# Attention step on one core: the last context row joins GpSimd's even fold, and three steps of the order move

## The chip, the cores and the metric

One core of one Trainium2 chip runs the whole program in one launch. The metric is the device time of a run in microseconds (us). Times of a profiled execution are counted from the start of its span. The engines are TensorE (matrix products, PE in the rows; its weight loads PEld), VectorE (DVE), ScalarE (ACT), GpSimd (POOL) and SyncE (SP, which issues most transfers).

## The reference

Input x is 16 x 256 x 2048, the context `ctx_4096` likewise. The stage that the change touches is the first of four:

```
x = x + autocorrelation(layernorm(x), ctx, ctx)
# per head channel, over the 256 times:
qf, kf = fft(q), fft(k)
corr = ifft(qf * conj(kf)).real
w, idx = top_k(corr, 11); w = softmax(w)
out[t] = sum_i w[i] * v[min(idx[i] + t, 255)]
```

Three stages follow: a 2048 x 2048 linear layer with low-rank additions picked by a gate, a channel attention that masks by the top channels of the context, and a router with 64 experts' biases. Each adds to x behind a layer norm. The change leaves them as they are.

## The kernel before, in words

`attention_phase` takes each of the 16 batches in 4 chunks of 512 channels, 64 chunks in all, with all 256 times as 2 tiles of 128 partitions. Fourier transforms are products on TensorE with constant cosine and sine matrices. To halve them, a tile of 256 times is folded first: sum and difference of its two halves, `ce` for the context (slots 0, 1 and 2), `xe` for x, which lies in `c_first`. Keys and values are the same context. Since a value behind the last time is the last row, the values are a series of double length that ends in 256 copies of that row. Of its spectrum, the odd frequencies (`bz`) come from the even sum less twice the last row (`ce` slot 2), and the even frequencies (`by`) are those of the keys, except that frequency 0 has L times the last row more. The keys' own frequency 0 would shift all lags alike and isn't used.

The work is a software pipeline written out by hand. Every engine runs `step(it, k)` for k = 0 to 7 in each of 8 rounds and 9 steps more, and in one step works on several chunks at once: folds of chunk k - 5 (`AFTER_S`), spectra and lags of chunk k - 6 (`AFTER_F`, f), weights of chunk k - 7 (`AFTER_T`, t), the inverse transform of chunk k - 8 (`AFTER_I`, g). What stands in a step's function is the order on that engine, and semaphores tie the engines. In one step:

- GpSimd: `inverse_sums` (L279, even products `prod_e`, then odd `prod_o`, into `zf`), `fold_x` (L305, L306), `split_step` (L332, the low part of the next stage's weights), `spectrum_sum` (L343 twice, `prod_q` into `pf`), `fold_ctx` (L318 even sum into slot 0, L319 difference into slot 1, L322 slot 2 = slot 0 less `vl2`), `token_sums` (L355 to L365, and one transfer for each batch).
- TensorE: spectra of x into `bx`, of keys into `by`, of values into `bz` (helper `folded`, L399), the inverse transform of g into `bu` (L439), eight transposes of the weights `wk` (L450), the lags of f from `pf` into `bx` (L458), and the weights' spectra into `by` and `bz` (L399).
- ScalarE: normalization, `vl2` = twice the last row (L511), copies of the keys' spectrum `by` into `kf` (L570 to L574) and of the values' into `vf`, exponentials for the softmax (L592), copies out of PSUM, and once per batch mean, squares and the root of the variance (L616). Where the function changes between root and exponential, a table load stands.
- VectorE: products with the spectra (L633, L634 for g; L705, L707 for f), the eleven largest lags (L750, L658, L695), the cut weights (L712), joins and sums of the output (L725 to L735), folds of the weights (L741, L742). One operation on one partition (L700) gives frequency 0, which is partition 0 of `kf`, its last row's term, L / 2 times twice the row:

```
dve.wait_ge(k_part, 3 * f + 2)
dve.scalar_tensor_tensor(kf[s][0:1, 0, :], vl2[s][0:1, :], L / 2.0, by[0:1, 0, :], ALU.mult, ALU.add).then_inc(dc_ok, 1)
...
dve.wait_ge(dc_ok, f + 1)
```

TensorE takes the transposes only after `dc_ok`, since both use `by`, and after all four tiles of `wk` are cut (`w_cut`).

Of the kernel before, what the change touches and what calls it, by code (L numbers as in the profile page):

```python
# [68 lines left out]
def attention_phase(nc, x, ctx, xT, dft, x1, x1_squares, wT, w_rows, w_split, w_sums, w_cols, ctx_pairs, x_first, c_first, ident, vl, v_twice, last_squares, x_in2, c_in2, sums_out):  # L69
# [24 lines left out]
    def sem(name):  # L94
        sems.append(nc.alloc_semaphore(name))
        return sems[-1]
    with stack:
# [31 lines left out]
        total, negative = sb("x_total", [P, TT]), sb("minus_mean", [P, TT])  # L129
        parts, var = sb("var_parts", [P, TT, PIECES]), sb("var", [P, TT])  # L130
        std = sb("std", [P, TT])
        rstd = sb("rstd", [P, TT])
        nmr = sb("nmr", [P, TT])
        bx, by, bz, bu = (pb(n, [P, 2, 512]) for n in ("bx", "by", "bz", "bu"))
# [17 lines left out]
        w_in = [sem(f"w0_in{i}") for i in range(2)]  # L152
        wn_in = [sem(f"w_rows_in{i}") for i in range(2)]
        w_out = [sem(f"w0_out{i}") for i in range(2)]
        w_scaled, w_hi, w_lo, w_summed, w_sums_out = map(sem, ("w0_scaled", "w0_hi", "w0_lo", "w0_summed", "w0_sums_out"))
        sq1_ok, halves_ok, chunk_ok, added_ok = map(sem, ("sq1_ok", "halves_ok", "chunk_ok", "added_ok"))
        N_CONST = 5
# [20 lines left out]
        def least(h, n):  # L178

            return not isinstance(h, int) or h >= n  # L180
# [90 lines left out]
        def _(pool):  # L271
# [36 lines left out]
            def fold_ctx(it, k):  # L308

                h = chunk(it, k, AFTER_S)  # L310
                if h is None:
                    return
                kk = k - AFTER_S
                s = kk % 2
                pool.wait_ge(cx_in[s], 16 * (4 * it + kk // 2 + 1))
                if least(h, 2):
                    pool.wait_ge(v_mm, h - 1)
                pool.tensor_tensor(ce[s][:, 0, :], cx[s][:, 0, :], cx[s][:, 1, :], ALU.add).then_inc(ce_ok, 1)  # L318
                pool.tensor_tensor(ce[s][:, 1, :], cx[s][:, 0, :], cx[s][:, 1, :], ALU.subtract).then_inc(ce_ok, 1)  # L319
                pool.wait_ge(vl2_ok, h + 1)  # L320
                pool.wait_ge(ce_ok, 2 * (h + 1))
                pool.tensor_tensor(ce[s][:, 2, :], ce[s][:, 0, :], vl2[s][:], ALU.subtract).then_inc(eo_ok, 1)  # L322

            def split_step(it, k):

# [46 lines left out]
            def step(it, k):  # L372
                inverse_sums(it, k)
                if it == 0 and k == AFTER_S:
                    fold_ctx(it, k)
                fold_x(it, k)
                split_step(it, k)
                spectrum_sum(it, k)
                if it or k != AFTER_S:
                    fold_ctx(it, k)  # L380
                token_sums(it, k)
                if it is ITS and k == AFTER_F:
                    pool.wait_ge(const_set, 3)
                    pool.wait_ge(xe_ok, 2 * LAST)
                    pool.wait_ge(ce_ok, 2 * LAST)
                    pool.wait_ge(q_mm, LAST)
                    for n in range(len(c_in2)):
                        pool.dma_start(c_first[:, n, :], ctx_pairs[0, :, n, :]).then_inc(c_in2[n], 16)
# [5 lines left out]
        def _(pe):  # L394
# [13 lines left out]
            def step(it, k):  # L408
# [3 lines left out]
                if f is not None:  # L412
                    kk = k - AFTER_F
                    if least(f, 1):
                        spectrum_of_x(f)
                    pe.wait_ge(ce_ok, 2 * (f + 1))
                    if least(f, 2):
                        pe.wait_ge(ze_mul, 2 * (f - 1))
                    elif f == 1:
# [20 lines left out]
                    mm.then_inc(i_mm, 1)  # L440
                if t is not None:
                    s = (k - AFTER_T) % 2
                    pe.wait_ge(w_cut, CT * (t + 1))
                    if f is not None:
                        pe.wait_ge(dc_ok, f + 1)
                    else:
                        pe.wait_ge(ze_mul, 2 * t)
                    for a in range(TT):
                        for j in range(CT):
                            mm = pe.transpose(by[:, a, j * P:(j + 1) * P], wk[s][:, j, a * P:(a + 1) * P], ident[:])  # L450
                    mm.then_inc(t_mm, 1)
                if f is not None:
# [19 lines left out]
        def _(act):  # L472
# [27 lines left out]
            def last_rows(it, k):  # L500
# [6 lines left out]
                act.wait_ge(vl_in[s], 16 * (4 * it + kk // 2 + 1))  # L507
                if least(h, 2):
                    act.wait_ge(eo_ok, h - 1)
                    act.wait_ge(dc_ok, h - 1)  # L510
                act.activation(vl2[s][:], vl[s][:], ACT.Copy, scale=2.0).then_inc(vl2_ok, 1)  # L511

            def mean(it, k, a):
# [39 lines left out]
            def step(it, k):  # L553
# [8 lines left out]
                split_step(it, k)  # L562
                mean(it, k, 1)
                squares(it, k, 1)
                if f is not None:
                    s = (k - AFTER_F) % 2
                    act.wait_ge(k_mm, f + 1)
# [40 lines left out]
                if t is not None:  # L608
# [1 line left out]
                    if least(t, 1):  # L610
                        act.wait_ge(fold_ok, 2 * t)
                    act.activation(wb[:], by[:, 1, :], ACT.Copy).then_inc(wb_sb, 1)
                b = batch(it, k - 3)
                if b is not None:
                    act.wait_ge(ln_mv, b + 1)
                    act.activation(std[:], var[:], ACT.Sqrt, bias=eps[:], scale=1.0 / D).then_inc(ln_std, 1)  # L616
                if f is not None and least(f, 2):
                    act.wait_ge(w_cut, CT * (f - 1))
                correlations(f, 0)
# [8 lines left out]
        def _(dve):  # L628
# [44 lines left out]
            def step(it, k):  # L673
# [22 lines left out]
                if f is not None:  # L696
                    s = (k - AFTER_F) % 2
                    dve.wait_ge(q_mm, f + 1)
                    dve.wait_ge(k_part, 3 * f + 2)
                    dve.scalar_tensor_tensor(kf[s][0:1, 0, :], vl2[s][0:1, :], L / 2.0, by[0:1, 0, :], ALU.mult, ALU.add).then_inc(dc_ok, 1)  # L700
                    if least(f, 1):
                        dve.wait_ge(p_sum, 2 * f)
                    dve.wait_ge(dc_ok, f + 1)
                    dve.wait_ge(k_part, 3 * f + 3)
                    dve.tensor_tensor(pq[:, 0:2, :], bx[:], kf[s][:, 0:2, :], ALU.mult).then_inc(p_mul, 1)  # L705
                    dve.wait_ge(k_sb, f + 1)
# [1878 lines left out]
```

## Time and profile before

| what | value |
|---|---|
| median of 3 runs | 3222.8 us (3222.43 to 3229.31) |
| the profiled execution | 3221.85 us, its span 3220.1 us |
| TensorE, VectorE busy | 2921.2 us (91%), 2743.1 us (85%) |
| ScalarE, GpSimd busy | 2258.1 us (70%), 1578.7 us (49%) |
| granted TensorE clock | 0.97 of full over the span |
| attention stage | from the start to about 1278 us |

The shares over the span mix stages: GpSimd is at work nine tenths of the time in the attention stage and less than two tenths behind it. The main stretch of that stage, in which every engine's step is complete, lies between about 86 and 1219 us.

### The profile page before, as it was taken

The numbers are of one execution on the slowest core, as the hardware profiler recorded it, in microseconds if no ns is written. First come the engines' busy times: TensorE is split into PE (matmuls) and PEld (weight loads), VectorE is DVE, ScalarE is ACT, GpSimd is POOL, SyncE is SP. The second block draws the span as 40 slices with busy tenths as digits, with TensorE's granted clock in tenths as the row PEclk, the third lists the DMA queues.
The fourth block names the chain that finished last, engine by engine and source line by source line (L and its number), as shares of the span: only waits on it lengthen the run. The fifth ranks groups of instructions, "written<-read, shape, count | busy, mean of one in ns | idle before, by whom it ended". The sixth has DMA issues, their size and how long they took to land. (4 is left out here: it accounts for less than half of the span.)

```text
span 3220.1 us, 47965 instructions
## 1 busy us (share of the span) xinstructions
PE 2921.2 (91%) x13554; PEld 1595.2 (50%) x13554; DVE 2743.1 (85%) x7168; ACT 2258.1 (70%) x5947; POOL 1578.7 (49%) x1161
## 2 busy tenths in 40 slices
PE   5999999999999996899999999999999999838886
PEld 3666666666666664445444454444445444412332
DVE  4999999999999997676888979788897978778996
ACT  6878888888888763665675857667586766467773
POOL 5899989998999994001212112121211212015776
PEclk8999999999999998999999999999999999859997
DMA  5555555555555544354564737456473744453664
GB/s 196 173 178 159 162 176 171 159 165 175 169 159 167 176 125 149 104 148 140 154 195 131 211 112 205 151 155 186 134 216 107 205 151 129 111 198 146 246 250 165
DMA packets 272044, 532.26 MB, mean 165 GB/s; under 512 B 32664, under 2 KB 132760, under 8 KB 248992
## 3 DMA queue, kind: packets, MB, share of 16 engines
q1 hardware_dynamic: 245600, 422.17, 42.0%
q10 hardware_dynamic: 15168, 71.34, 7.8%
q0 software_dynamic: 11008, 35.66, 3.3%
q8 instruction: 108, 1.77, 0.2%
q14 instruction: 160, 1.31, 0.1%
HBM read 401.07 MB, written 128.02 MB: 164 GB/s over the span
## 5 line engine op out<-in xcount | busy, mean ns | idle before, releaser
L1057 PE MATMUL acc<-xh,wq 128*128 128x512 f16 x4096 | 1204.5, 381 | 45.7 <-DVE x_first L1714 16.4
L1057 PE MATMUL acc<-xl,wq 128*128 128x512 f16 x2048 | 758.1, 380 | 0.0
L1276 ACT ACTIVATE unused<-c_first,minus_guess 128x256 bf16<-128x256 f32 x1024 | 505.2, 494 | 266.5 <-DVE minus_guess L1588 224.1
L1057 PEld LDWEIGHTS acc<-xh,wq 128*128 128x128 f16 x4096 | 399.2, 98 | 530.6 <-DVE x_first L1714 22.0
L986 POOL DMA_DIRECT2D c_first<-ctx_pairs x120 | 66.4, 554 | 859.1 <-DVE mk L1639 848.7
L1057 PEld LDWEIGHTS acc<-xl,wq 128*128 128x128 f16 x2048 | 200.9, 98 | 243.1 <-issue 2.5
L439 PEld LDWEIGHTS bu<-m_iz,zf 128*128 128x128 f32 x2048 | 278.9, 191 | 49.9 <-issue 35.2
L439 PE MATMUL bu<-m_iz,zf 128*128 128x128 f32 (+2 forms) x2048 | 293.0, 301 | 4.7 <-DVE zf L640 4.7
L458 PE MATMUL bx<-m_ic,pf 128*128 128x256 f32 x1024 | 239.5, 387 | 35.2 <-POOL pf L343 35.2
L458 PEld LDWEIGHTS bx<-m_ic,pf 128*128 128x128 f32 x1024 | 191.7, 192 | 70.9 <-POOL pf L343 46.9
L1258 ACT ACTIVATE unread<-cf 128x256 bf16<-128x256 f32 x256 | 106.1, 415 | 129.1 <-DVE feat_pair L1687 92.7
L1276 ACT ACTIVATION_READ_ACCUMULATOR unused<-c_first,minus_guess 128x1 f32 x1024 | 191.2, 187 | 0.0
L279 POOL TENSOR_TENSOR zf<-prod_e 128x1024 f32<-128x1024 f32 x62 | 146.5, 2364 | 87.9 <-DVE prod_e L634 87.9
L343 POOL TENSOR_TENSOR pf<-prod_q 128x512 f32<-128x512 f32 x128 | 160.1, 1273 | 8.6 <-DVE prod_q L705 8.6
L2093 POOL TENSOR_TENSOR ost<-x,a 128x1024 f32<-128x1024 f32 x64 | 149.4, 2366 | 11.2 <-ACT a L2317 11.2
L279 POOL TENSOR_TENSOR zf<-prod_o 128x1024 f32<-128x1024 f32 x62 | 146.4, 2361 | 0.0
L399 PE MATMUL by<-ce,m_e 128*128 128x512 f32 x256 | 122.2, 600 | 19.6 <-POOL ce L319 19.6
L2099 POOL TENSOR_TENSOR sq<-sq 128x1024 f32<-128x1024 f32 x32 | 75.5, 2360 | 129.8 <-DVE c_parts L2473 67.9
L570 ACT ACTIVATE kf<-by 128x512 f32<-128x512 f32 x64 | 38.2, 597 | 132.1 <-PE by L399 132.1
L2273 ACT ACTIVATE gc<-mk,att 128x256 f32<-128x256 uint8 x256 | 128.9, 587 | 2.3 <-DVE att L2379 2.1
L1276 ACT ACTIVATE signs<-c_first,minus_guess 128x256 bf16<-128x256 f32 x256 | 126.0, 493 | 5.9 <-DVE minus_guess L1588 5.9
L2175 PE MATMUL lw<-x,rt 128*66 128x512 f32 x256 | 121.9, 612 | 6.9 <-DVE x L2394 6.9
(358 smaller groups left out, 7019.3 us busy)
## 6 DMA issues: line engine op xcount, KB each, us to landing
wq<-w_split SPq DMA_DIRECT2D x512, 256.0 KB, 3.2
c_first<-ctx SPq DMA_DIRECT2D x64, 512.0 KB, 6.8
xt<-xT SPq DMA_DIRECT2D x64, 512.0 KB, 6.4
x_pairs<-xo SPq DMA_DIRECT2D x64, 512.0 KB, 3.3
c_first<-ctx_pairs POOLq DMA_DIRECT2D x128, 256.0 KB, 4.7
x<-xn_pairs SPq DMA_DIRECT2D x32, 1024.0 KB, 5.6
out_pairs<-ost SPq DMA_DIRECT2D x32, 1024.0 KB, 5.0
x_first<-x SPq DMA_DIRECT2D x15, 2048.0 KB, 7.6
```

What stands on the lines that cost most here:

```text
L279: pool.tensor_tensor(out, v[:, :, 0, :], v[:, :, 1, :], ALU.add).then_inc(added, 1)
L343: pool.tensor_tensor(pf[(k - AFTER_F) % 2][:, a, :], pq[:, 2 * a, :], pq[:, 2 * a + 1, :], ALU.add).then_inc(p_sum, 1)
L399: mm = pe.matmul(out[:, m, :], mats[:, m, :], src[:, first if m == 0 else 1, :], start=True, stop=True)
L439: mm = pe.matmul(bu[:, j // 2, (j % 2) * L + c0:(j % 2) * L + c1], zf[s][:, a, j * P:(j + 1) * P], m_iz[:, a, c0:c1], start=a == 1 and j % ...
L458: mm = pe.matmul(bx[:, j // 2, (j % 2) * L:(j % 2 + 1) * L], pf[s][:, a, j * P:(j + 1) * P], m_ic[:, a, :], start=a == 0, stop=a == TT - 1)
L1057: return pe.matmul(acc[b][:], ws[(WQ * o + k // CK) % WR][:, k % CK, a, :], x[:, k, :], start=start, stop=False)
L1258: act.activation(unread[:, 0, :], cf[n % 4][:], ACT.Copy, accum_out=fp[:, 1, n % 2, n // 2:n // 2 + 1]).then_inc(csum_ok, 1)
L1276: act.activation(signs[:, u // 2, t] if n == COUNTS - 1 else unused[u % 2][:], ct[k % CR][:, t], ACT.Sign, bias=guess[q % 2][:, u:u + 1], ...
L2093: pool.tensor_tensor(ost[c][:, h % CH * HK:(h % CH + 1) * HK, :], xr[s][:, h * HK:(h + 1) * HK, :], a1[s][:].unsqueeze(1).broadcast_to([P, ...
L2099: pool.tensor_tensor(v[:, 0:HK, :], v[:, 0:HK, :], v[:, HK:CK, :], ALU.add).then_inc(half_ok, 1)
L2175: pe.matmul(lw[0:A, :], rt[:, k, :], xr[s][:, k, :], start=k == 0, stop=False)
L2273: g = act.activation(gc[c][:, k - c * CK, t], mk[s][:, k, t], ACT.Identity, bias=att[:, 1, k % 2, bass.ds(b, 1), k // 2], scale=att[:, 0, ...
```

## The change

Four things, all in `attention_phase`:

1. The context's even fold. GpSimd puts the even sum into slot 2, adds `vl2` to it into slot 0 (a new addition on 128 x 512), and subtracts `vl2` from slot 2 in place. An addend that is the same at all 128 folded times reaches only frequency 0, so this gives frequency 0 what L700 gave it. VectorE's L700 and its waits go; `dc_ok` is now signalled by the new addition, and TensorE's fold of the keys waits for it.
2. GpSimd does `split_step` and `spectrum_sum` ahead of `fold_x`, except in the very first step with folds.
3. TensorE transposes tile by tile of channels, each behind its own `w_cut`, and waits for `k_sb` in place of `dc_ok`.
4. ScalarE takes the root one step later (at the start of a batch's step, ahead of the keys' copies) and right behind it a one-column exponential into `warm`.

```diff
 # gpsimd, fold_ctx
-                pool.tensor_tensor(ce[s][:, 0, :], cx[s][:, 0, :], cx[s][:, 1, :], ALU.add).then_inc(ce_ok, 1)
+                pool.tensor_tensor(ce[s][:, 2, :], cx[s][:, 0, :], cx[s][:, 1, :], ALU.add).then_inc(ce_ok, 1)
                 pool.tensor_tensor(ce[s][:, 1, :], cx[s][:, 0, :], cx[s][:, 1, :], ALU.subtract).then_inc(ce_ok, 1)
                 pool.wait_ge(vl2_ok, h + 1)
                 pool.wait_ge(ce_ok, 2 * (h + 1))
-                pool.tensor_tensor(ce[s][:, 2, :], ce[s][:, 0, :], vl2[s][:], ALU.subtract).then_inc(eo_ok, 1)
+                pool.tensor_tensor(ce[s][:, 0, :], ce[s][:, 2, :], vl2[s][:], ALU.add).then_inc(dc_ok, 1)
+                pool.wait_ge(dc_ok, h + 1)
+                pool.tensor_tensor(ce[s][:, 2, :], ce[s][:, 2, :], vl2[s][:], ALU.subtract).then_inc(eo_ok, 1)
 # gpsimd, step
-                fold_x(it, k)
+                if it == 0 and k == AFTER_S:
+                    fold_x(it, k)
                 split_step(it, k)
                 spectrum_sum(it, k)
+                if it or k != AFTER_S:
+                    fold_x(it, k)
 # tensor, step
-                    pe.wait_ge(ce_ok, 2 * (f + 1))
+                    pe.wait_ge(dc_ok, f + 1)
...
-                    pe.wait_ge(w_cut, CT * (t + 1))
                     if f is not None:
-                        pe.wait_ge(dc_ok, f + 1)
+                        pe.wait_ge(k_sb, f + 1)
...
-                    for a in range(TT):
-                        for j in range(CT):
+                    for j in range(CT):
+                        pe.wait_ge(w_cut, CT * t + j + 1)
+                        for a in range(TT):
                             mm = pe.transpose(by[:, a, j * P:(j + 1) * P], wk[s][:, j, a * P:(a + 1) * P], ident[:])
 # scalar: last_rows, then step
-                    act.wait_ge(dc_ok, h - 1)
...
                 squares(it, k, 1)
+                b = batch(it, k - CH)
+                if b is not None:
+                    act.wait_ge(ln_mv, b + 1)
+                    act.activation(std[:], var[:], ACT.Sqrt, bias=eps[:], scale=1.0 / D).then_inc(ln_std, 1)
+                    if least(b, 1):
+                        act.wait_ge(exp_ready, b)
+                    act.activation(warm[:], eps[:], ACT.Exp).then_inc(exp_ready, 1)
...
-                b = batch(it, k - 3)
-                if b is not None:
-                    act.wait_ge(ln_mv, b + 1)
-                    act.activation(std[:], var[:], ACT.Sqrt, bias=eps[:], scale=1.0 / D).then_inc(ln_std, 1)
 # vector, step
-                    dve.wait_ge(k_part, 3 * f + 2)
-                    dve.scalar_tensor_tensor(kf[s][0:1, 0, :], vl2[s][0:1, :], L / 2.0, by[0:1, 0, :], ALU.mult, ALU.add).then_inc(dc_ok, 1)
                     if least(f, 1):
                         dve.wait_ge(p_sum, 2 * f)
-                    dve.wait_ge(dc_ok, f + 1)
```

GpSimd, one step of the main stretch, from the inverse sums to the token sums (`c_first` is where `xe` and the loaded context lie, `k_mean_ok` is `dc_ok`), before:

```order
L279 TENSOR_TENSOR zf<-prod_e 128x1024 [waits ze_mul,i_mm]
L279 TENSOR_TENSOR zf<-prod_o 128x1024 [waits zo_mul]
L305 TENSOR_TENSOR c_first<-x_first 128x512 [waits x_normed,q_mm]
L306 TENSOR_TENSOR c_first<-x_first 128x512
L332 TENSOR_TENSOR w_parts<-w_f_1,w_parts 128x4x128 [waits w0_hi]
L343 TENSOR_TENSOR pf<-prod_q 128x512 [waits p_mul,c_mm]
L343 TENSOR_TENSOR pf<-prod_q 128x512 [waits p_mul]
L318 TENSOR_TENSOR ce<-c_first 128x512 [waits v_mm,cx_in1]
L319 TENSOR_TENSOR ce<-c_first 128x512
L322 TENSOR_TENSOR ce<-ce,v_last_twice 128x512 [waits c_folded,v_last_twice]
L355 TENSOR_TENSOR xt<-xt 128x512 [waits sq1_ok]
```

and after:

```order
L281 TENSOR_TENSOR zf<-prod_e 128x1024 [waits ze_mul,i_mm]
L281 TENSOR_TENSOR zf<-prod_o 128x1024 [waits zo_mul]
L336 TENSOR_TENSOR w_parts<-w_f_1,w_parts 128x4x128 [waits w0_hi]
L347 TENSOR_TENSOR pf<-prod_q 128x512 [waits p_mul,c_mm]
L347 TENSOR_TENSOR pf<-prod_q 128x512 [waits p_mul]
L307 TENSOR_TENSOR c_first<-x_first 128x512 [waits x_normed,q_mm]
L308 TENSOR_TENSOR c_first<-x_first 128x512
L320 TENSOR_TENSOR ce<-c_first 128x512 [waits v_mm,cx_in1]
L321 TENSOR_TENSOR ce<-c_first 128x512
L324 TENSOR_TENSOR ce<-ce,v_last_twice 128x512 [waits c_folded,v_last_twice]
```

The spectrum sums moved up past x's fold. Behind L324 stands one row more, the subtraction in place, which waits for `k_mean_ok`, and then the token sums as before.

ScalarE, the step in which a batch's root now stands, after:

```order
L505 ACTIVATE w_parts<-w_f_1 128x4x128 [waits w0_out1,w0_scaled]
L574 ACT_TABLE_LOAD
L574 ACTIVATE std<-var,eps 128x2 [waits ln_mv]
L577 ACT_TABLE_LOAD
L577 ACTIVATE exp_warm<-eps 128x1 [waits exp_ready]
L583 ACTIVATE kf<-by 128x512 [waits ze_mul,k_mm]
```

Before, the load and the root stood one step earlier, behind `w_back` (L612), and the second load stood ahead of the exponentials (L592) of this step.

## Rows read from the trace of the kernel before

**Rows 1.** Stretches of the span: busy us and count of each engine, clock, DMA.

```profile
200.00:1280.00 1080.00, 993.48 (x4256) 667.05 (x4254) 1012.49 (x2293) 827.75 (x1515) 945.68 (x746) 0.99 0.52 163
```

**Rows 2.** Groups from 300 to 1140 us: busy us, mean ns | idle before, releaser.

```profile
L458 PE MATMUL bx<-m_ic,pf 128*128 128x256 f32 x720 | 166.2, 384 | 19.7 <-POOL pf L343 19.7
...
L279 POOL TENSOR_TENSOR zf<-prod_e 128x1024 f32<-128x1024 f32 x44 | 104.0, 2364 | 56.5 <-DVE prod_e L634 56.5
...
L355 POOL TENSOR_TENSOR xt<-xt 128x512 f32<-128x512 f32 x45 | 57.4, 1275 | 3.8 <-ACT xt L623 3.8
...
L570 ACT ACTIVATE kf<-by 128x512 f32<-128x512 f32 x44 | 26.3, 597 | 86.7 <-PE by L399 86.7
```

**Rows 3.** GpSimd's timeline in one step: start, duration, operation [idle before it].

```profile
652.62 2.37 POOL L279 TENSOR_TENSOR zf<-prod_e 128x1024 f32<-128x1024 f32 x1 [1.30 <-DVE prod_e L634]
...
657.26 1.27 POOL L305 TENSOR_TENSOR c_first<-x_first 128x512 f32<-128x512 f32 x1
...
659.74 1.15 POOL L332 TENSOR_TENSOR w_parts<-w_f,w_parts 128x512 f16<-128x512 f32 x1
660.86 2.50 POOL L343 TENSOR_TENSOR pf<-prod_q 128x512 f32<-128x512 f32 x2
...
664.54 1.27 POOL L319 TENSOR_TENSOR ce<-c_first 128x512 f32<-128x512 f32 x1
665.96 1.28 POOL L322 TENSOR_TENSOR ce<-ce,att 128x512 f32<-128x512 f32 x1
667.19 1.27 POOL L355 TENSOR_TENSOR xt<-xt 128x512 f32<-128x512 f32 x1
668.54 0.73 POOL L362 TENSOR_TENSOR xt<-xt 128x256 f32<-128x256 f32 x1
...
671.39 2.35 POOL L279 TENSOR_TENSOR zf<-prod_e 128x1024 f32<-128x1024 f32 x1 [0.22 <-DVE prod_e L634]
```

**Rows 4.** Timeline of the other engines around the same step.

```profile
644.64 3.72 PE L458 MATMUL bx<-m_ic,pf 128*128 128x256 f32 x16 [0.61 <-POOL pf L343]
...
650.12 1.23 DVE L633 TENSOR_TENSOR prod_e<-by,kf 128x1024 f32<-128x1024 f32 x1
...
653.35 1.88 PE L399 MATMUL by<-ce,m_e 128*128 128x512 f32 x4
...
655.26 0.60 ACT L570 ACTIVATE kf<-by 128x512 f32<-128x512 f32 x1 [0.66 <-PE by L399]
...
656.75 0.66 DVE L700 SCALAR_TENSOR_TENSOR kf<-v_last_twice,by 1x512 f32<-1x512 f32 x1
...
659.97 0.48 DVE L712 SCALAR_TENSOR_TENSOR wk<-co,top,bz 128x256 f32<-128x256 f32 x1
...
661.72 1.09 PE L450 MATMUL by<-ident,wk 128*128 128x128 f32 x8 [0.37 <-DVE wk L712]
...
663.41 3.72 PE L458 MATMUL bx<-m_ic,pf 128*128 128x256 f32 x16 [0.60 <-POOL pf L343]
...
664.76 0.30 ACT L616 ACTIVATE std<-var,eps 128x2 f32<-128x2 f32 x1
```

**Rows 5.** Timelines of GpSimd and ScalarE in the first 90 us.

```profile
17.23 2.24 POOL L319 TENSOR_TENSOR ce<-c_first 128x512 f32<-128x512 f32 x1
...
51.29 1.28 ACT L592 ACT_TABLE_LOAD   x1
...
66.25 2.35 POOL L279 TENSOR_TENSOR zf<-prod_e 128x1024 f32<-128x1024 f32 x1 [9.14 <-DVE prod_e L634]
...
68.97 0.60 ACT L570 ACTIVATE kf<-by 128x512 f32<-128x512 f32 x1 [3.07 <-PE by L399]
...
85.57 2.36 POOL L279 TENSOR_TENSOR zf<-prod_e 128x1024 f32<-128x1024 f32 x1 [2.25 <-DVE prod_e L634]
```

**Rows 6.** Timeline of the end of the main stretch.

```profile
1219.34 2.36 POOL L279 TENSOR_TENSOR zf<-prod_e 128x1024 f32<-128x1024 f32 x1 [2.10 <-DVE prod_e L634]
...
1229.37 3.62 PE L458 MATMUL bx<-m_ic,pf 128*128 128x256 f32 x16
```

More of the change, by code:

```diff
@@ L131, in attention_phase @@
         std = sb("std", [P, TT])
+        warm = sb("exp_warm", [P, 1])
         rstd = sb("rstd", [P, TT])
@@ L154, in attention_phase @@
         w_out = [sem(f"w0_out{i}") for i in range(2)]
+        exp_ready = sem("exp_ready")
         w_scaled, w_hi, w_lo, w_summed, w_sums_out = map(sem, ("w0_scaled", "w0_hi", "w0_lo", "w0_summed", "w0_sums_out"))
```

## The prediction

> **What bounds the kernel now.** I read the stretches first, then the groups of instructions inside the attention stage, then one step of it engine by engine. In the main stretch of the attention stage four engines are all nearly full: 1080 us hold 1012 of VectorE, 993 of TensorE, 946 of GpSimd and 828 of ScalarE [rows 1]. Shares alone don't name the bound, so the waits decide. The change touches only this stage, and the 64 chunks go through it as equal steps: from GpSimd's even inverse sum at 85.57 to the one at 1219.34 lie 60 steps, so a step takes 1133.77 / 60 = 18.90 us [rows 5, 6].
>
> GpSimd idles in a step at one place: ahead of the even inverse sum it waits for VectorE's products, 56.5 us in 44 steps or 1.28 each, and ahead of the token sums 3.8 in 45, 0.08 each [rows 2]. TensorE idles for the spectrum sums (pf), and ScalarE for the keys' spectrum 86.7 in 44, 1.97 a step [rows 2].
>
> The step's path closes in a circle. From the start of the inverse transform to lags (TensorE on pf, 644.64) to the products it leads to (VectorE, 650.12) pass 5.48 us; to the even inverse sum (652.62) 2.50; through both inverse sums (4.64), x's fold (2.48) and the weights' low part (1.12) to the first spectrum sum (660.86) 8.24; and to TensorE's next start (663.41) 2.55 [rows 3, 4]. That sums to 18.77, the length of an ordinary step. So GpSimd's order is the path, and x's fold lies on it although nobody in the circle needs it.
>
> **Part 1: spectrum sums ahead of x's fold.** x's fold leaves the circle: 18.77 - 2.48 = 16.29. Nothing is saved in GpSimd's own work, only moved. What takes over? One candidate is the circle through ScalarE: from TensorE on pf to its fold of ce 8.71 (644.64 to 653.35), to the keys' copies 1.91, to VectorE's cut of the weights 4.71, to the transposes 1.75, in all 17.08, and then the eight transposes, about 1.0 [rows 4]: 18.1.
>
> **Part 2: transposes by tile.** TensorE now takes tile 0 when VectorE has cut it, so behind the last tile only two of eight transposes are left, 0.27 of 1.09. That circle becomes 17.35. TensorE's own work is about 18.77 less its two gaps of 0.37 and about 0.6 ahead of the transposes and of pf [rows 4]: 17.8.
>
> **Part 3: the last context row.** VectorE loses the 1x512 operation of 0.66 us [rows 4]. GpSimd gains an addition on 128x512, which the partitions of the tile make as long as its neighbours. Its price is one operation plus one wait for GpSimd's own result. The row that resembles it is the subtraction behind L319, which waits in the same way: from the start of L319 (664.54) to the start of L322 (665.96) pass 1.42, of which 0.15 is the wait, while an operation without a wait follows its neighbour about 0.04 before the neighbour's listed end [rows 3]. Bounds: 1.23 if the hand-over cost nothing, some 1.6 if it cost as much as TensorE's 0.37 behind VectorE [rows 4]. I take 1.42, since it is the same engine, shape and kind of wait. (The Trainium skill, GPSIMD Engine Reference, section 4.1, would keep two-input elementwise work on VectorE, as GpSimd is about twice as slow at it. The trace agrees in the main, and the move is from one partition to 128 at the same length; by the rule alone the move only costs.)
>
> GpSimd's step is then 18.90 - 1.28 - 0.08 of idle, 0.05 less for back-to-back starts, 17.49, plus 1.42: **18.91 to 18.93**. That is more than TensorE's 17.8, VectorE's (1012 / 1080 of 18.90, less 0.66, 17.1) and both circles. The idle that the first two parts make usable is just what the third part fills. So GpSimd is the bound, at about the old step: +0.025 x 60 = **+1.5 us**.
>
> Does anything starve it? With its even inverse sum at 0, pf ends at 8.24 - 2.48 + 2.50 = 8.26, TensorE starts there, and the products are there at 8.3 + 5.48 + 2.5 = 16.3. GpSimd comes back at 18.9, or at 18.1 in the one step of four that has an addition of 0.73 and its wait less [rows 3]: 1.8 to 2.6 us to spare. Both products for pf are made before the weights are cut, so by 8.3 + 8.71 + 1.91 + 4.71 = 23.6 after the same zero [rows 4]; GpSimd wants the second at 18.1 + 4.64 + 1.12 + 1.2 = 25.0 at the earliest. The even context row is folded at 8.3 + 2.5 + 3.9 = 14.7, against TensorE's use at 17.0. The loads that wait for folds are now released up to 3.7 us later, with over a step to go. So all of TensorE's small gains vanish in that cover; were the cover gone, they would be worth 18.1 - 17.35.
>
> **Part 4: root ahead of the keys' copies.** A load of the activation table takes 1.28 [rows 5]. Once in four steps one load stood ahead of the exponentials, on the ScalarE circle (steps there take 19.3 in place of 18.8). Now load, root of 0.30, load and a one-column exponential, by the root's row at most as long [rows 4], 3.16 in all, stand where ScalarE waits 3.07 in such a step [rows 5]. The keys are hardly late, and VectorE asks for the root after its products, about a microsecond later. The gain of 0.56 in every fourth step is again under GpSimd's bound, so nothing is added in the main stretch. By the Trainium skill (ScalarE: Activation LUTs, "What ACT_TABLE_LOAD costs") each switch has a drain of 1.38 besides, in all 5.8; no row shows one. By it the keys would be 2.8 late, still inside the 3.4 that this step (behind GpSimd's longest, 20.0) has ahead of pf, so the sum would stay.
>
> **The ends**, where GpSimd is not full. Before the first inverse sum a table load goes from ahead of the exponentials (51.29), the transposes overlap the cuts, and against that the first normalization waits behind the new load: about -1.3 - 1.1 + 0.6 = -1.8, so 66.25 becomes 64.5. The step behind it lasted 19.32 [rows 5] and falls to GpSimd's own 18.05: -1.3. Together **-3.1**. At the end TensorE starts on pf 10.03 us after the last even inverse sum on GpSimd [rows 6]. Now TensorE is ahead; it needs the odd inverse sum (4.7), 2.3 of products and 1.1 of transposes, 8.1. ScalarE and VectorE follow the end of the products, so **-1.8**. The drain after it and the rest of the kernel are untouched.
>
> Sum: +1.5 - 3.1 - 1.8 = **-3.4 us**. Against the profiled execution's 3221.85 that is 3218.5; the median of the runs shown is 1 us above it, so the forecast is **3219.4**, no change that can be told.
>
> **The rivals.**
> (a) *The new hand-over costs more.* The odd subtraction now overwrites the tile that the even addition has just read, and waits for it. On an engine without idle each hundredth counts 60 times. At 0.5 in place of 0.15 the stage is 21 us longer, 3240; from 0.16 more per step on (9.8 / 60) it is told from no change. Against it is the constant 0.15 behind L319. Chance 0.12.
> (b) *The hand-over is free*, hidden under the next instruction's start: -60 x 0.15 = -9, 3211. The in-kind row speaks against. Chance 0.08.
> (c) *The ends give nothing*, since a load or the barrier there takes it: 3224. Chance 0.12.
> (d) *GpSimd is not the bound*, for its spans are called rough. Then a step is TensorE's 17.8 to 18.1, and 0.8 x 60 = 48 us go, 3171. But starts are not modelled, and they follow each other without a hole. Chance 0.03.
> (e) *Engines collide.* At 17.23 a 128x512 GpSimd operation took 2.24, while VectorE worked on two operands of SBUF [rows 5]. If the added operation hit such a one in each step, 0.97 x 60 = 58 us more, 3278. In the main stretch one operand of VectorE's large operations lies in PSUM, and GpSimd's rows there keep their length. Chance 0.03. The Trainium skill (SBUF — State Buffer, "SBUF: two separate sides") has the rule: such a pair locks each other out for a whole instruction; the row agrees.
>
> **How the numbers follow.** The forecast has 0.62. What a measurement can tell is 0.2%, 6.4 us. Of the forecast's own spread (each hand-over and each end by a microsecond or two) 0.07 falls beyond -6.4 and 0.01 beyond +6.4. Faster: 0.07 + 0.06 from (b) + 0.03 = 0.16. Slower: 0.12 + 0.03 + 0.01 = 0.16. Same: 0.68. The range reaches from (b), 3211, over (c) to the middle of (a), 3233.
>
> **What would show it.** GpSimd's idle ahead of the even inverse sum near nothing in the main stretch; steps of 18.0, 18.85, 18.85 and 20.0, mean 18.9; the new addition and the subtraction each 1.42 from start to start; TensorE's waits for pf and for the cuts replaced by one ahead of the inverse products, for the even inverse sum; no table load ahead of the exponentials; VectorE less busy by 64 x 0.66 = 42 us. Wrong: idle on GpSimd that stays over 0.3 a step, or a step off 18.9 by more than 0.1.

## The result, and the profile after

| | before | after |
|---|---|---|
| median of 14 runs each | 3225.3 us (3221.1 to 3229.4) | 3216.9 us (3212.6 to 3221.4) |
| ratio | | 0.9974, 95% interval 0.9966 to 0.9982 |
| profiled execution | 3221.85 us | 3217.74 us |

The changed kernel is faster by 8.4 us, 0.26%. The interval spans 0.2%, the bound below which the prediction called a difference none, so it is a small gain just at that bound. In the profiled executions, which one can follow row by row, the difference is 4.1 us. The runs of each kernel scatter over some 8 us, so one execution can't settle the last few microseconds; the lengths of the steps below are far steadier.

First the stretches after (busy us and count of each engine, clock, DMA), the row that answers to [rows 1]:

```profile
200.00:1280.00 1080.00, 1001.80 (x4257) 658.90 (x4257) 979.43 (x2231) 827.88 (x1525) 1013.89 (x800) 0.99 0.53 164
```

GpSimd went from 946 to 1014 of 1080 us, VectorE from 1012 to 979. GpSimd is now the fullest engine. The groups from 300 to 1140 us (busy, mean ns | idle before, releaser) say that it waits for nobody, where [rows 2] had 56.5 and 3.8:

```profile
L465 PE MATMUL bx<-m_ic,pf 128*128 128x256 f32 x720 | 167.4, 386 | 9.7 <-POOL pf L347 9.7
...
L446 PE MATMUL bu<-m_iz,zf 128*128 128x256 f32 x352 | 106.9, 385 | 15.5 <-POOL zf L281 15.5
...
L281 POOL TENSOR_TENSOR zf<-prod_e 128x1024 f32<-128x1024 f32 x44 | 104.0, 2363 | 0.2
...
L718 DVE SCALAR_TENSOR_TENSOR wk<-co,top,bz 128x256 f32<-128x256 f32 x176 | 74.2, 477 | 22.8 <-ACT bz L605 22.8
...
L359 POOL TENSOR_TENSOR xt<-xt 128x512 f32<-128x512 f32 x45 | 57.5, 1277 | 0.0
```

The others wait. Who waits for whom in the same stretch (us in total, times, the longest):

```profile
DVE wk L718 <- ACT bz L605: 22.8, 44, 0.8
...
PE bu L446 <- POOL zf L281: 15.5, 11, 1.4
PE by L406 <- DVE w_fold L748: 14.2, 35, 0.6
PE bx L465 <- POOL pf L347: 9.7, 34, 0.3
```

TensorE now waits ahead of the inverse products (L446) for the inverse sums, where it waited for nothing before, but only in one step of four. Its wait for the spectrum sums is halved (19.7 in [rows 2]) and not gone, and a wait for VectorE's folds of the weights has come up. Before, TensorE waited 32.1 us for the cut weights ahead of the transposes; now it doesn't. VectorE's cut weights wait for ScalarE's exponentials in every step, before only in those with a table load (11.8 us, 13 times). VectorE's busy time over the whole span fell from 2743.1 to 2703.0 us, the 42 us of its small operation in the main.

GpSimd's timeline in one step and the beginning of the next (start, duration, operation [idle before it]), which answers to [rows 3]:

```profile
642.01 1.27 POOL L320 TENSOR_TENSOR ce<-c_first 128x512 f32<-128x512 f32 x1
643.24 1.26 POOL L321 TENSOR_TENSOR ce<-c_first 128x512 f32<-128x512 f32 x1
644.65 1.28 POOL L324 TENSOR_TENSOR ce<-ce,v_last_twice 128x512 f32<-128x512 f32 x1
646.01 1.28 POOL L326 TENSOR_TENSOR ce<-ce,v_last_twice 128x512 f32<-128x512 f32 x1
647.25 1.27 POOL L359 TENSOR_TENSOR xt<-xt 128x512 f32<-128x512 f32 x1
...
649.40 0.73 POOL L369 TENSOR_TENSOR x_squares<-x_squares,xt 128x256 f32<-128x256 f32 x1
650.09 2.36 POOL L281 TENSOR_TENSOR zf<-prod_e 128x1024 f32<-128x1024 f32 x1
...
668.17 0.73 POOL L369 TENSOR_TENSOR x_squares<-x_squares,xt 128x256 f32<-128x256 f32 x1
669.43 0.56 POOL L374 DMA_DIRECT2D x_squares<-x_squares  x1 [0.54 <-POOL x_squares L369]
670.01 2.37 POOL L281 TENSOR_TENSOR zf<-prod_e 128x1024 f32<-128x1024 f32 x1
```

What the reader is to see: each operation starts 0.04 us before its neighbour's listed end, with three kinds of holes left. Ahead of the even addition (L324, start 644.65, neighbour's end 644.50) it is 0.15; ahead of the subtraction in place (L326, 646.01 against 645.93) it is 0.08; ahead of the transfer 0.54. From 650.09 to 670.01 the long step takes 19.92. The steps are 17.95, 18.80, 18.80 and 19.93, and over the main stretch:

```profile
65.60 2.36 POOL L281 TENSOR_TENSOR zf<-prod_e 128x1024 f32<-128x1024 f32 x1 [3.10 <-DVE prod_e L643]
...
83.89 2.36 POOL L281 TENSOR_TENSOR zf<-prod_e 128x1024 f32<-128x1024 f32 x1
...
1216.15 2.35 POOL L281 TENSOR_TENSOR zf<-prod_e 128x1024 f32<-128x1024 f32 x1
```

(1216.15 - 83.89) / 60 = 18.87 us a step, against 18.90 before [rows 5, 6]. For each experiment below the length of a step is worked out in the same way, from the even inverse sums on GpSimd.

ScalarE in the step with the root, the order that the change made (the row of [rows 5] with 3.07 us of idle was the same place):

```profile
665.34 0.63 ACT L505 ACTIVATE w_parts<-w_f 128x512 f16<-128x512 f32 x1
665.99 1.28 ACT L574 ACT_TABLE_LOAD   x1
667.28 0.30 ACT L574 ACTIVATE std<-var,eps 128x2 f32<-128x2 f32 x1
667.60 1.28 ACT L577 ACT_TABLE_LOAD   x1
668.89 0.20 ACT L577 ACTIVATE exp_warm<-eps 128x1 f32<-128x1 f32 x1
669.44 0.60 ACT L583 ACTIVATE kf<-by 128x512 f32<-128x512 f32 x1 [0.35 <-PE by L406]
```

Loads, root and the one-column exponential take 3.10 us, and ScalarE still waits 0.35 for the keys' spectrum. Nothing like a drain of 1.38 us (the Trainium skill, ScalarE: Activation LUTs, "What ACT_TABLE_LOAD costs") shows: the first load starts 0.02 us after the operation ahead of it, the root 0.01 after its load, the second load 0.02 after the root.

### The profile page after: what moved, and what is told of

The parts are those of the page before. It is cut to its first block and busy times, and to the rows that moved or that the text cites. A ratio compares the mean times of both kernels' runs of the same rounds, so it can differ in the third digit from the quotient of the medians.

```text
span 3216.0 us, 47917 instructions
## 1 busy us (share of the span) xinstructions
PE 2930.3 (91%) x13554; PEld 1585.4 (49%) x13554; DVE 2703.0 (84%) x7104; ACT 2255.0 (70%) x5963; POOL 1658.0 (52%) x1225
## 3 DMA queue, kind: packets, MB, share of 16 engines
q14 instruction: 160, 1.31, 0.1%
## 5 line engine op out<-in xcount | busy, mean ns | idle before, releaser
L1063 PE MATMUL acc<-xh,wq 128*128 128x512 f16 x4096 | 1205.8, 381 | 47.4 <-DVE x_first L1720 17.9
L446 PE MATMUL bu<-m_iz,zf 128*128 128x128 f32 (+2 forms) x2048 | 295.7, 302 | 26.1 <-POOL zf L281 20.6
L446 PEld LDWEIGHTS bu<-m_iz,zf 128*128 128x128 f32 x2048 | 275.3, 191 | 81.0 <-issue 66.2
L406 PE MATMUL by<-w_fold,m_e 128*128 128x512 f32 x256 | 128.4, 624 | 27.5 <-DVE w_fold L748 25.5
L718 DVE SCALAR_TENSOR_TENSOR wk<-co,top,bz 128x256 f32<-128x256 f32 x256 | 107.9, 477 | 34.0 <-ACT bz L605 34.0
```

The lines of the kernel that those rows point to most:

```text
L406: mm = pe.matmul(out[:, m, :], mats[:, m, :], src[:, first if m == 0 else 1, :], start=True, stop=True)
L446: mm = pe.matmul(bu[:, j // 2, (j % 2) * L + c0:(j % 2) * L + c1], zf[s][:, a, j * P:(j + 1) * P], m_iz[:, a, c0:c1], start=a == 1 and j % ...
L718: dve.scalar_tensor_tensor(wk[s][:, j, :], co[s][:, j, :], top[s][:, j, TOPK - 1:TOPK], bz[:, j // 2, (j % 2) * L:(j % 2 + 1) * L], ALU.is ...
L1063: return pe.matmul(acc[b][:], ws[(WQ * o + k // CK) % WR][:, k % CK, a, :], x[:, k, :], start=start, stop=False)
```

## The experiments

The theory (A): before, the path was the circle through GpSimd's order, 18.77 us; after, GpSimd is without idle and its own work, 18.87, is the bound; without the added addition it would not be, and the other three parts of the change would be worth far more. The rival (B): GpSimd's work bounds both kernels, or VectorE's small operation stands on the path. The numbers measured are medians; each comes with its ratio to the kernel before, run on the same chip. Differences between two changed kernels can be off by a few microseconds, since not all of them ran on the same chip; the lengths of the steps are the firmer measure there. "Part 1" to "part 4" are the parts of the prediction: 1 the sums ahead of x's fold, 2 the transposes by tile, 3 the last row's addition, 4 the root.

| run | what it is | median us | ratio (95%) | us a step |
|---|---|---|---|---|
| before | | 3223.6 to 3225.8 | 1 | 18.90 |
| after | | 3216.9 | 0.9974 (0.9966 to 0.9982) | 18.87 |
| e1 | before + sums ahead of x's fold | 3206.4 | 0.9944 (0.9930 to 0.9958) | 18.64 |
| e2 | after without the addition | 3191.0 | 0.9897 (0.9883 to 0.9912) | 18.40 |
| e3 | before + root moved | 3213.6 | 0.9967 (0.9956 to 0.9978) | 18.77 |
| e4 | before + addition | 3247.2 | 1.0074 (1.0062 to 1.0086) | 19.09 |
| e5 | before + transposes by tile | 3223.5 | 0.9996 (0.9987 to 1.0004) | 18.90 |
| e6 | after, waits swapped | 3213.3 | 0.9967 (0.9955 to 0.9979) | 18.80 |
| e7 | e2 + folds of the weights ahead | 3236.4 | 1.0039 (1.0027 to 1.0051) | 19.18 |
| e9 | after, token sums' transfer by SyncE | 3199.9 | 0.9931 (0.9918 to 0.9944) | 18.58 |
| e11 | e2, transfer by SyncE | 3187.9 | 0.9880 (0.9863 to 0.9896) | 18.40 |
| e12 | e11 + w_back ahead | 3184.0 | 0.9866 (0.9850 to 0.9883) | 18.30 |
| e13 | e12 + folds ahead | 3183.2 | 0.9869 (0.9853 to 0.9886) | 18.31 |
| e14 | e13 without VectorE's operation | 3182.8 | 0.9867 (0.9851 to 0.9884) | 18.30 |

### One part at a time: e1, e3, e5, e4

e1 is the kernel before with part 1 (not shown: the very first step with folds keeps the old order):

```diff
-                fold_x(it, k)
                 split_step(it, k)
                 spectrum_sum(it, k)
+                fold_x(it, k)
```

> The kernel before with only GpSimd's spectrum sums (and the weights' low part) put ahead of x's fold. Theory A (GpSimd is the bound of the changed kernel only because of the added addition; before it the circle through GpSimd's order was): the circle loses 2.48 us, GpSimd's own work is 17.5 a step, and the circle through ScalarE with eight whole transposes takes over at 18.1, once in four steps with 1.28 of a table load: mean step 18.4, about 29 us faster than before. Rival B (GpSimd's total work bounds the kernel before as well, so an order changes nothing): within 5 us of before.

Measured: 17 us faster, step 18.64. B falls: an order alone does change the time. But A's size was too large by some 12 us, since the circle that takes over is longer than I had made it. e2 shows which one.

e3 moves only the root and its loads (what the change's diff shows of ScalarE's step).

> The kernel before with only the root and its table loads moved ahead of the keys' copies. Theory A: the step that was 19.3 long once in four falls to 18.77, 15 x 0.56 = 8 us, and 1 us at the start: 9 us faster than before. Rival B (the 19.3 comes from the transfer of the token sums, not from the load): no change within 2 us.

Measured: 10 us faster, and the step of 19.3 is gone: every step takes 18.75 to 18.80, mean 18.77. That is A's size, and B falls.

e5 takes only the transposes by tile (what the diff shows of them on TensorE, with the wait for `dc_ok` kept beside the one for `k_sb`).

> The kernel before with only the transposes taken tile by tile. Theory A (the circle through GpSimd's order, 18.77, bounds three steps of four; in the fourth the table load puts the transposes last): 0.5 us in every fourth step, 15 x 0.5 = 8 us faster at most. Rival B (the transposes stand on the path of every step): 0.8 x 60 = 48 us faster.

Measured: nothing (0.9996), where A had up to 8 us and B 48; both fall short, B by far. In three steps of four TensorE's spared wait came back ahead of the lags, as A has it: from 300 to 1140 us it waits 39.2 us for `pf`, before 19.7. The step with the late exponentials stays at 19.3. In TensorE's timeline of such a step the lags start right behind the transposes, but then the weights' fold is not there yet:

```profile
679.71 1.55 PE L451 MATMUL by<-ident,wk 128*128 128x128 f32 x8 [0.53 <-DVE wk L713]
681.23 3.72 PE L459 MATMUL bx<-m_ic,pf 128*128 128x256 f32 x16
685.24 1.98 PE L399 MATMUL by<-w_fold,m_e 128*128 128x512 f32 x4 [0.29 <-DVE w_fold L743]
```

What the transposes gave, the wait of 0.29 for `w_fold` took: late cut weights delay VectorE's whole list behind them, not only the transposes.

e4 does only the last row's addition on GpSimd (the `fold_ctx` part, with VectorE's operation gone).

> The kernel before with only the last row's addition on GpSimd and VectorE's operation gone. Theory A: GpSimd's steps are 18.0, 18.8, 18.8 and 19.95 while its circle still asks 18.77 (19.3 once) of each, so long steps are not made up by short ones: mean 19.2, about 15 to 19 us slower than before. Rival B (VectorE's 0.66 stands on the path of the keys): faster than before by up to 42 us.

Measured: slower by 0.74%, 24 us, step 19.09. The step lengths are 18.74, 18.79, 18.80 and 19.92, so the mechanism is as expected, a long GpSimd step is not made up by a short one, and B falls. The stage explains (19.09 - 18.90) x 60 = 11 us of the 24. The profiled execution was at the low end of this kernel's runs, 3235 of 3235 to 3255, at a granted clock of 0.971 over the span; the others had 0.965 to 0.969. What they had more lies where I have no rows, and its cause is open.

### All but the addition: e2

```diff
+ parts 1, 2 and 4 of the prediction
  fold_ctx, vector step: as before (L700 on VectorE stays, and the waits for it)
```

> The changed kernel with VectorE's one-partition operation put back and GpSimd's added addition left out. Theory A: GpSimd's work falls from 18.87 to 17.5 a step, TensorE's own 17.8 becomes the bound, mean step 17.9, some 57 us less than the changed kernel and 63 less than before. Rival B (GpSimd's seeming saturation is a product of listed spans, and VectorE's operation of 0.66 us stands on the path): VectorE's operation back costs 0.66 x 64 = 42 us more than the changed kernel, or at best no gain.

Measured: 33 us faster than before and 26 faster than the changed kernel, step 18.40. B falls clearly: with VectorE's 0.66 us back and GpSimd's 1.36 gone the kernel is faster, so the addition on GpSimd costs more than VectorE's operation. What the latter costs by itself is read from the rows: from the keys' copies to the cut weights pass 4.70 us in an ordinary step both with it (before) and without it (e4 and the changed kernel), so there it costs nothing. A's direction holds and its size doesn't: I had 17.9. Who waits for whom in 300 to 1140 us (total, times, longest) names the circle that I had missed:

```profile
PEld by L404 <- DVE w_fold L751: 52.7, 45, 1.6
...
PE by L404 <- DVE w_fold L751: 34.7, 45, 1.2
```

TensorE waits in every step for VectorE's folds of the weights; before, only its weight loads did, 3.2 us in 12 steps. Around one step:

```profile
661.29 0.47 DVE L721 SCALAR_TENSOR_TENSOR wk<-co,top,bz 128x256 f32<-128x256 f32 x1
...
664.55 1.66 DVE L744 SCALAR_TENSOR_TENSOR xo<-bu,wrec,xt 128x256 f32<-128x256 f32 x4
...
666.73 0.68 DVE L751 TENSOR_TENSOR w_fold<-by,w_back 128x512 f32<-128x512 f32 x1
...
667.47 1.98 PE L404 MATMUL by<-w_fold,m_e 128*128 128x512 f32 x4 [0.54 <-DVE w_fold L751]
...
672.72 1.88 PE L404 MATMUL by<-ce,m_e 128*128 128x512 f32 x4
...
674.64 0.60 ACT L583 ACTIVATE kf<-by 128x512 f32<-128x512 f32 x1 [3.65 <-PE by L404]
...
679.33 0.48 DVE L721 SCALAR_TENSOR_TENSOR wk<-co,top,bz 128x256 f32<-128x256 f32 x1
```

From the cut weights to the folds' end 6.12, to TensorE's fold of ce 5.31, to the keys' copies 1.92, to the next cut weights 4.69: 18.04. The same four stretches in the three steps behind give 18.29, 18.75 and 18.54. The mean of the four is 18.40, the measured step. None of the four has slack in the rows: TensorE waits 0.54 for the folds and runs back to back up to the fold of ce, ScalarE waits 3.65 for that, and the rest is ScalarE's list up to the exponentials. (In the kernel before, the second stretch took up to 5.79, since TensorE had waited for `pf`.) My circle took the way from the cut weights through the transposes and the lags, 17.35; the way through VectorE's list (joins, output sums, folds) is a microsecond longer.

### Is GpSimd the bound of the changed kernel? e9, e6

e9 takes the transfer off GpSimd in the changed kernel; SyncE issues it behind a wait that it has anyway (not shown: the last one stands behind the loop):

```diff
 # gpsimd, token_sums
-                if c == CH - 1:
-                    ...
-                    pool.dma_start(x1_squares[...], total[:]).then_inc(sums_out[bb % 2], 16)
 # sync, step, behind sp.wait_ge(added_ok, h - 1)
+                    done = STEPS * it + k - AFTER_XT - 2
+                    if done >= 0 and done % CH == CH - 1:
+                        sp.dma_start(x1_squares[...], sums[done // CH % 2][:]).then_inc(sums_out[done // CH % 2], 16)
```

> The changed kernel with the transfer of a batch's token sums issued by SyncE, not by GpSimd; no arithmetic moves. Theory A (GpSimd without idle is the bound of the changed kernel): its step with the transfer loses 1.18 us, once in four steps, 15 x 1.18 = 18 us faster than the changed kernel. Rival B (the circle through VectorE's order or TensorE is the bound there): no change within 3 us.

Measured: 17 us less than the changed kernel by the medians, 14 by the two ratios, step 18.58. GpSimd's long step fell from 19.93 to 18.77 and the other three kept their length:

```profile
659.41 0.74 POOL L376 TENSOR_TENSOR x_squares<-x_squares,xt 128x256 f32<-128x256 f32 x1
660.09 2.37 POOL L288 TENSOR_TENSOR zf<-prod_e 128x1024 f32<-128x1024 f32 x1
```

The inverse sum follows the token sums without the transfer and its hole of 0.54. 15 x 1.16 = 17.4, and (18.87 - 18.58) x 60 gives the same: all that GpSimd is spared is gained. This is the test that tells A from B.

e6 is the changed kernel with two waits in the other order:

```diff
-                pool.wait_ge(vl2_ok, h + 1)
                 pool.wait_ge(ce_ok, 2 * (h + 1))
+                pool.wait_ge(vl2_ok, h + 1)
```

> The changed kernel with GpSimd's two waits ahead of the even addition in the other order: first for its own sum, then for the doubled last row. The hole ahead of that addition is 0.14 us, the one ahead of the subtraction, which has one wait, 0.08. If the last wait before an instruction costs the 0.06 more when it is the one for the own result: the hole falls to 0.08 and the kernel by 60 x 0.06 = 4 us. Rival: the hole stays at 0.14 and the time within 2 us.

GpSimd's timeline has the hole at 0.08 (642.30 to 642.38), and from 300 to 1140 us the holes there add up to 3.5 us in 45 steps, where the changed kernel had 6.5:

```profile
641.01 1.29 POOL L321 TENSOR_TENSOR ce<-c_first 128x512 f32<-128x512 f32 x1
642.38 1.27 POOL L324 TENSOR_TENSOR ce<-ce,v_last_twice 128x512 f32<-128x512 f32 x1
```

The step falls from 18.87 to 18.80, 4 us, and the median by 3.6. The intervals of the two kernels overlap, so the median alone would not show it; the rows do, and the rival falls.

### Past the changed kernel: e7, e11, e12, e13, e14

If VectorE's list is the circle of e2, its output sums should leave it. e7 is e2 with this:

```diff
+                if t is not None:  # the folds of the weights, L741 and L742 of before
+                    ...
                 if g is not None:
                     for j in range(CT):
                         dve.scalar_tensor_tensor(xo[s][:, j, :], ...).then_inc(x1_sum, 1)
```

> The kernel of the second experiment (all but the addition on GpSimd) with VectorE's folds of the weights put ahead of its four sums of the output. Theory A' (formed after the first runs: without GpSimd's addition a circle through VectorE's order bounds the step at 18.29: cut weights, joins, output sums, weights' folds 6.4, TensorE up to its fold of ce 5.3, keys 1.9, exponentials 4.8): the output sums, 1.7 us, leave that circle, TensorE's own 17.8 and GpSimd's long step of 18.75 remain, mean 18.1, about 18 us less than the second experiment (3173). Rival B' (GpSimd's long steps set the mean there too): less than 5 us gained.

Measured: slower, by 45 us against e2, step 19.18, where A' and B' both had a gain. VectorE now stands at its folds and waits for ScalarE's `w_back`, which in two steps of four is queued behind a mean or squares of x:

```profile
651.16 0.59 ACT L613 ACTIVATE xo<-bu 128x508 f32<-128x508 f32 x1 [0.85 <-PE bu L444]
...
651.66 1.14 ACT L550 ACTIVATE unread_squares<-x_first,minus_mean 128x1024 bf16<-128x1024 f32 x1
...
654.68 0.57 ACT L625 ACTIVATE w_back<-by 128x512 f32<-128x512 f32 x1
...
655.29 0.69 DVE L742 TENSOR_TENSOR w_fold<-by,w_back 128x512 f32<-128x512 f32 x1 [2.07 <-ACT w_back L625]
```

2.07 us of idle on a full engine. The output sums had covered that wait.

e11 is e2 with the transfer by SyncE, as in e9.

> The kernel of the second experiment (all but the addition on GpSimd) with the transfer of the token sums issued by SyncE. Theory A' (VectorE's circle of 18.29 bounds most steps there, and GpSimd's long step the fourth): the long step of 19.1 falls, but the short one of 17.3 behind it rises; 2 to 6 us faster than the second experiment. Rival B' (GpSimd is the bound there as in the changed kernel): 18 us faster.

Measured: 3 us less than e2 by the medians, and no shorter step, 18.40. The long step went (19.1 to 18.3) and the short one behind it grew (17.5 to 18.3). So where GpSimd is not the bound, the same relief that gave 17 us to the changed kernel gives next to nothing.

e12 is e11 with ScalarE's `w_back` ahead of mean and squares:

```diff
+                if t is not None:
+                    act.wait_ge(t_mm, t + 1)
+                    ...
+                    act.activation(wb[:], by[:, 1, :], ACT.Copy).then_inc(wb_sb, 1)
                 mean(it, k, 0)
                 squares(it, k, 0)
```

> The kernel of e11 with ScalarE's copy w_back put ahead of the mean, the squares and the weights' row sums. Theory A'': in the two steps of four that hold a mean or squares, w_back and so VectorE's folds were late (18.76 in place of 18.29): up to 0.47 x 15 to 30 = 7 to 14 us faster than e11. Rival: the step of 18.76 has another cause, or the later lags' copies give it back: within 2 us.

Measured: step 18.30, 0.10 less than e11, which is 6 us and less than the 7 to 14 expected; the medians differ by 4, within their intervals. The step of 18.76 became 18.43, and one of 18.18 follows.

e13 then puts the folds ahead as in e7.

> The kernel of e12 with VectorE's folds of the weights ahead of its sums of the output, as in e7, where they waited 2 us for w_back. Theory: with w_back early the folds no longer wait, the output sums leave the circle, and TensorE's own 17.8 is left: 0.4 x 60 = 24 us faster than e12 (some 3155). Rival: with the output sums later, ScalarE's squares of them come later ahead of its other work and the step grows as in e7: slower than e12.

Measured: as e12. The slowdown of e7 is gone, so the late `w_back` was its cause (the transfer by SyncE, in which e13 differs as well, changed no step in e11), but the 24 us were not there either. I took VectorE itself for the bound, as it seemed to wait for nobody; e14 tests that by leaving out its one-partition operation. It leaves out the last context row's term at frequency 0 of the values' spectrum.

> The kernel of e13 without VectorE's one-partition operation and without anything in its place: it leaves out the last context row's term at frequency 0 of the values' spectrum. Theory (in e13 VectorE is the bound, since it waits for nobody but 0.2 us for the lags' copies and the step stays at 18.3 whatever order its folds have): each step loses up to 0.66 us of VectorE's, down to TensorE's own 17.8, so 0.5 x 60 = 30 us faster than e13, some 3153. Rival (the 18.3 is a circle through ScalarE or PSUM in which that operation doesn't stand): less than 5 us.

Measured: nothing; the step is 18.30. The rival holds, so VectorE was not the bound of e13. In 300 to 1140 us its spared time became waiting for the exponentials and for ScalarE's copy of the inverse transform. Who waited for whom, e13:

```profile
PE bz L406 <- DVE prod_o L645: 14.2, 46, 0.3
...
DVE top L764 <- ACT co L559: 8.5, 45, 0.3
DVE bu L736 <- ACT xo L615: 5.9, 26, 0.2
```

and e14:

```profile
DVE wk L718 <- ACT bz L605: 19.2, 46, 0.7
...
DVE bu L731 <- ACT xo L613: 17.3, 34, 0.6
PE bz L406 <- DVE prod_o L643: 14.1, 46, 0.3
...
DVE top L759 <- ACT co L557: 8.8, 46, 0.3
```

In e13 the operation was not fully hidden under ScalarE's list, as it was in the kernel before: there the cut weights start 4.70 us after the keys' copies with or without it. In e13 four steps on end have 4.97, 4.68, 5.16 and 5.10, in e14 4.68, 4.68, 4.80 and 4.75. Up to 0.36 us was gained at the cut weights, and the joins behind them gave it back by waiting for the copy of the inverse transform. The waits for the products and for the lags' copy are the same in both runs. With the joins' wait they name the path: TensorE's inverse transform, ScalarE's copy of it, VectorE's joins, folds and output sums, ScalarE's copies, VectorE's maxima and products, and TensorE again, which waits in every step for those products. This is read from the waits; no run takes that circle apart. It has little left to give: TensorE is busy 820.5 of the 840 us in e13, 17.9 us a step. The fastest kernels that compute the whole result are e12 and e13, 1.3% faster than before.

## Why the prediction was right, and where it was off

The time lies in the range, and the bound was the one predicted: GpSimd without idle, and four steps of the predicted lengths that repeat. e9 and e2 show it from both sides. TensorE waits for the even inverse sum as predicted, but in one step of four only; its wait for `pf` was to be replaced and stayed at half, and the wait for VectorE's folds of the weights was not foreseen. The change was -3.4 us by the forecast and -8.4 by the medians, -4.1 by the profiled executions; that the gain would be over 0.2% had only a chance of 0.16. That -3.4 lies near the -4.1 of the profiled pair is in part luck: the main stretch came out 3.0 better than forecast and the start 1.4 worse. By its steps, in the rows:

- *Part 3, 1.42 from start to start.* L321 to L324 is 1.41, as predicted; L324 to L326 is 1.36, not 1.42. The hole ahead of an own result is 0.08, and the 0.14 to 0.15 of the row I took came from the order of that row's two waits (e6). This made the main stretch 18.87 x 60 in place of 18.925 x 60, -1.5 us where +1.5 stood. It is the largest mistake of the sum. Rival (a), a dearer hand-over, was wrong in sign; of rival (b), a free one, 0.06 of the 0.15 came true.
- *Part 1, the next circle.* "In all 17.08, and then the eight transposes: 18.1", and 17.35 by tile, left out VectorE's list from the cut weights to the weights' folds. That way takes 18.0 to 18.75, 18.4 in the mean (e2). This cost the forecast nothing, because GpSimd's 18.87 hid it, but rival (d)'s 3171 was too low: e2 gave 3191.
- *Part 2, no gain under the bound*: e5 gives none even alone, since TensorE then waits for `pf` and, in the fourth step, for the folds of the weights.
- *Part 3, VectorE's 0.66 is not on the path*: right for the changed kernel by GpSimd's zero idle, and for the kernel before by the 4.70 us from keys' copies to cut weights, which e4 has as well; e14 shows the same of the step in a kernel in which GpSimd does wait.
- *Part 4*: 0.56 in every fourth step, hidden by GpSimd in the change, and there when alone (e3, 10 us with the start). The keys' copies were not late (0.35 of idle left). The sum with two drains would be 5.9 and not 5.8; none shows.
- *The ends.* The start gave 1.7 (85.57 to 83.89), not 3.1: the step behind the first inverse sum took 18.29, not GpSimd's 18.05, as GpSimd waited 0.18 in it for VectorE's products. In e2, with less work on GpSimd, the same step takes 18.29 too (64.58 to 82.87), so it is one of the circles beside GpSimd. The part before it gave 0.65 in place of 1.8. The end: the next stage's first GpSimd operation came 5.1 us earlier (1278.04 to 1272.91), the last even inverse sum 3.2, so 1.9 as against 1.8.
- The stage sums to -5.1. The stages behind it gave 1 us back in the profiled pair, with no instruction of theirs changed; I have no cause for that, nor for the 4 us between the profiled pair and the medians.

The gains of the parts don't add: alone, the sums ahead give 17 us, the root 10 and the transposes 0, and the three together 33 (e2). The addition costs 24 alone and 26 on top of those three, and all four give 8.

## What to carry to other kernels

When engines pipeline a loop with a fixed order each, add up an engine's whole list as well as the circle that now bounds: taking work out of the circle is worth nothing if the engine is then filled to the old step with something new. And before a value is put on "what takes over", walk each consumer's list in order, not the shortest way through the data: here the way through VectorE's list was a microsecond longer than the one through the product that seemed to need it. An engine that looks full may still wait inside its list for a partner, and then sparing it an operation gives nothing.

## What the runs showed of the hardware

- GpSimd started an operation that waits for its own last result 0.08 us after that result's listed end, and 0.14 to 0.15 after it when a wait that is long satisfied stands before that one in the program (0.14 to 0.08 by swapping the two waits, e6). An operation without a wait started 0.04 before its neighbour's listed end. Ahead of a transfer of its own result the hole was 0.54.
- A 128x512 addition on GpSimd took 1.27 to 1.28 us (medians; at most 1.31) in the main stretch of the changed kernel. There one operand of each of VectorE's large products (`by`, `bz` or `bx`) lay in PSUM. The one of 2.24 us at 17.23 [rows 5] ran beside a VectorE operation on two SBUF operands, which itself took 2.28 in place of 1.28. No run tests what separates the two cases.
